# Softplus sum through PSUM on TensorE and DVE, and the router's small steps on GpSimd, in a four-layer kernel

## The diff under test

The logarithm is taken of 1 + e directly, by ScalarE's bias, and kept apart from e. GpSimd computes (e + 1) - 1 in one instruction. TensorE adds the logarithm and the negative of that value in PSUM, by products with an identity and a negative identity. DVE takes the minimum of this sum and zero, adds e, and in a second instruction adds max(x, 0), which gives the step size. Of the router's steps five go to GpSimd: the difference from the largest logit, the masked weights, the stored weights, the running count of the mask, and the row numbers for the sends. DVE sorts the slots straight into the rows that are sent, which become 140 words long instead of 136, and the token numbers come into those rows by DMA. The sends, the logarithm and the small steps have other places in the engines' programs.

```diff
 RT = 4
-ROUTE = 18
-ROW = D + 2 * TOP
+ROUTE, SIDE = 11, 5
+SLOTS = 2 * TOP
+ROW = D + SLOTS + TOP
 WGT = 2 * FF + FT + D
...
         du_s = carve(HALF, SEQ)
-        sp_e, sp_w, sp_t = carve(HALF, SEQ), carve(HALF, SEQ), carve(HALF, SEQ)
+        sp_e, sp_l, sp_t = [carve(HALF, SEQ) for _ in range(3)]
         yg = carve(HALF, SEQ)
...
         slot1_all, weight_all = late_carve(TILES, EXPERTS), late_carve(TILES, EXPERTS)
-        rows_c = late_carve(TILES, TOP)
         mask_sum = late_carve(EXPERTS)
...
         rb_b, r_bias = late_carve(EXPERTS), late_carve(EXPERTS)
-        ones_c, tri = late_carve(P), late_carve(P)
+        ones_c, tri, neg_ident = late_carve(P), late_carve(P), late_carve(P)
         logits, found = late_carve(RT, EXPERTS + TOP), late_carve(RT, EXPERTS + TOP)
-        top8, slots = late_carve(RT, 2 * TOP), late_carve(RT, 2 * TOP)
+        top8 = late_carve(RT, 2 * TOP)
         weight, mask, chosen, slot1 = [late_carve(RT, EXPERTS) for _ in range(4)]
...
         dbl_ps, dt_ps = bank(4, SEQ), bank(5, HALF, SEQ)
+        rest_ps = bank(5, HALF, SEQ)
         y_ps = [bank(6 + h, SEQ) for h in range(HALF)]
...
         sp_abs, sp_exp, sp_pos, sp_ln = [sem(f"softplus_{n}") for n in ("abs", "exp", "positive", "ln")]
-        sp_one, sp_back, sp_rest = sem("one_plus_exp"), sem("one_taken_back"), sem("log_rest_ready")
-        sp_capped, sp_log = sem("ln_capped"), sem("logarithm_ready")
+        sp_capped = sem("log_rest_capped")
+        sp_back, sp_sum = sem("one_taken_back"), sem("log_rest_ready")
         dt_done, du_done = sem("dt_ready"), sem("du_ready")
...
         lg_full, route_step, rexp_done = sem("logits_full"), sem("route_steps"), sem("router_exp")
+        side_step = sem("route_side_steps")
         rank_full, pay_x = sem("ranks_counted"), sem("rows_x_ready")
...
         N_MAM = 16 * 9
-        N_ROUT = 16 * 5
+        N_ROUT = 16 * 4
         N_CLEAR = 16 * (ALL_TILES // CLEAR)
...
             r_v = t["router_constants"]
-            sp.dma_start(rows_c.rearrange("p t k -> p (t k)"), r_v[:, 0:TILES * TOP]).then_inc(r_loaded, 16)
             sp.dma_start(mask_sum, r_v[:, TILES * TOP:TILES * TOP + EXPERTS]).then_inc(r_loaded, 16)
...
                     wait_apart(sp, sent, PER_PAIR * r)
+                sp.dma_start(pay[:, :, D + SLOTS:], r_v[:, bass.ds(RT * TOP * r, RT * TOP)].rearrange("p (t k) -> p t k", k=TOP)
+                             ).then_inc(pay_x, 16)
                 wait_apart(sp, x3_stored, 16 * (2 * r + 2))
...
             def in_proj_z(bb):
-                ge(pe, sp_pos, bb)
+                ge(pe, dt_done, bb)
                 for h in range(HALF):
...
                 last.then_inc(dt_full, 1)
+            def softplus_rest(bb):
+                pe.wait_ge(sp_ln, bb + 1)
+                pe.wait_ge(sp_back, bb + 1)
+                nc.tensor.matmul(rest_ps, neg_ident, sp_t, start=True, stop=False)
+                nc.tensor.matmul(rest_ps, ident, sp_l, start=False, stop=True).then_inc(sp_sum, 1)
...
-                pe.wait_ge(route_step, ROUTE * r + 6)
+                pe.wait_ge(route_step, ROUTE * r + 5)
+                ge(pe, side_step, SIDE * r)
                 nc.tensor.matmul(rank_ps, tri, mask, start=True, stop=False)
...
                 sum_states(b, j, 4)
+                if has_next:
+                    softplus_rest(b + 1)
                 if has_second:
...
             dt_proj(0)
+            softplus_rest(0)
             in_proj_u(1, 0)
...
             def body(p, has_prev, routes, sends, last):
-                batch(2 * p, 0, p - 1, has_prev, True, not last, routes, ROUTE * (p - 2) + 11 if sends else None)
+                batch(2 * p, 0, p - 1, has_prev, True, not last, routes, ROUTE * (p - 2) + 9 if sends else None)
                 batch(2 * p + 1, 1, p - 1, True, not last, not last, routes, ROUTE * (p - 1) + 1 if routes else None)
...
         def experts_pe(pe):
-            pe.wait_ge(route_step, ROUTE * LAST + 13)
+            pe.wait_ge(side_step, SIDE * LAST + 4)
             pe.wait_ge(hc_done, SCANS * BATCH)
...
-                act.wait_ge(sp_back, bb + 1)
-                nc.scalar.activation(sp_w, sp_w, ACT.Ln).then_inc(sp_ln, 1)
+                act.wait_ge(sp_exp, bb + 1)
+                nc.scalar.activation(sp_l, sp_e, ACT.Ln, bias=1.0).then_inc(sp_ln, 1)
...
             def router_exp(r):
-                act.wait_ge(route_step, ROUTE * r + 3)
+                act.wait_ge(side_step, SIDE * r + 1)
                 nc.scalar.activation(weight, weight, ACT.Exp).then_inc(rexp_done, 1)
...
                 decays(b, j, 4)
-                decays(b, j, 5)
                 if has_next:
                     softplus_ln(b + 1)
+                decays(b, j, 5)
                 decays(b, j, 6)
...
-            def cap_ln(bb):
-                dve.wait_ge(sp_ln, bb + 1)
-                nc.vector.tensor_tensor(sp_w, sp_w, sp_t, ALU.min).then_inc(sp_capped, 1)
+            def cap_rest(bb):
+                dve.wait_ge(sp_sum, bb + 1)
+                nc.vector.scalar_tensor_tensor(rest_ps, rest_ps, 0.0, sp_e, ALU.min, ALU.add).then_inc(sp_capped, 1)
+            def step_size(bb, j):
+                dve.wait_ge(sp_capped, bb + 1)
+                nc.vector.tensor_tensor(dt_s[j], rest_ps, dt_s[j], ALU.add).then_inc(dt_done, 1)
...
-            def below_largest(r):
+            def fill_top(r):
                 dve.wait_ge(route_step, ROUTE * r + 2)
-                nc.vector.tensor_tensor(weight, logits[:, :, 0:EXPERTS], top8[:, :, 0:1].to_broadcast([P, RT, EXPERTS]),
-                                        ALU.subtract).then_inc(route_step, 1)
                 nc.vector.memset(top8[:, :, TOP:], FOUND).then_inc(route_step, 1)
...
             def take_largest(r):
-                wait_apart(dve, route_step, ROUTE * r + 4)
+                wait_apart(dve, route_step, ROUTE * r + 3)
                 for i in range(RT):
...
             def find_mask(r):
-                dve.wait_ge(route_step, ROUTE * r + 5)
+                dve.wait_ge(route_step, ROUTE * r + 4)
                 nc.vector.tensor_tensor(mask, found[:, :, 0:EXPERTS], logits[:, :, 0:EXPERTS],
...
-            def masked_weight(r):
+            def weight_sum(r):
+                dve.wait_ge(side_step, SIDE * r + 2)
+                nc.vector.tensor_reduce(w_sum, chosen, AX.X, ALU.add).then_inc(route_step, 1)
+            def invert_sum(r):
                 dve.wait_ge(route_step, ROUTE * r + 6)
-                dve.wait_ge(rexp_done, r + 1)
-                nc.vector.tensor_tensor(chosen, mask, weight, ALU.mult).then_inc(route_step, 1)
-            def weight_sum(r):
-                dve.wait_ge(route_step, ROUTE * r + 7)
-                nc.vector.tensor_reduce(w_sum, chosen, AX.X, ALU.add).then_inc(route_step, 1)
-            def invert_sum(r):
-                dve.wait_ge(route_step, ROUTE * r + 8)
                 nc.vector.reciprocal(w_sum, w_sum).then_inc(route_step, 1)
-            def store_weight(r):
-                dve.wait_ge(route_step, ROUTE * r + 9)
-                nc.vector.tensor_tensor(weight_all[:, bass.ds(RT * r, RT), :], chosen,
-                                        w_sum.unsqueeze(2).to_broadcast([P, RT, EXPERTS]), ALU.mult).then_inc(route_step, 1)
...
                 nc.vector.tensor_tensor(slot1, rank_ps, mask, ALU.mult).then_inc(route_step, 1)
+                nc.vector.tensor_tensor(slot1_all[:, bass.ds(RT * r, RT), :], rank_ps, mask, ALU.mult).then_inc(route_step, 1)
                 nc.vector.tensor_reduce(mask_new, mask.rearrange("p t e -> p e t"), AX.X, ALU.add).then_inc(route_step, 1)
...
             def sort_slots(r):
-                dve.wait_ge(route_step, ROUTE * r + 12)
-                nc.vector.tensor_tensor(mask_sum, mask_sum, mask_new, ALU.add).then_inc(route_step, 1)
-                nc.vector.tensor_copy(slot1_all[:, bass.ds(RT * r, RT), :], slot1).then_inc(route_step, 1)
-                for i in range(RT):
-                    last = nc.vector.max(slots[:, i, :], slot1[:, i, :])
-                last.then_inc(route_step, 1)
-            def fill_rows(r):
-                dve.wait_ge(route_step, ROUTE * r + 15)
+                wait_apart(dve, route_step, ROUTE * r + 10)
                 if not (isinstance(r, int) and r == 0):
                     wait_apart(dve, sent, PER_PAIR * r)
-                nc.vector.tensor_copy(pay[:, :, D:D + TOP], slots[:, :, 0:TOP]).then_inc(route_step, 1)
-                nc.vector.tensor_copy(pay[:, :, D + TOP:], rows_c[:, bass.ds(RT * r, RT), :]).then_inc(route_step, 1)
-                nc.vector.tensor_scalar(pay_i, slots[:, :, 0:TOP], -1.0, None, ALU.add).then_inc(route_step, 1)
+                for i in range(RT):
+                    last = nc.vector.max(pay[:, i, D:D + SLOTS], slot1[:, i, :])
+                last.then_inc(route_step, 1)
...
                 if sends and j == 0:
-                    fill_rows(r - 1)
+                    sort_slots(r - 1)
                 scan(b, j, 2)
```

(160 more changed lines are left out.)

## What the kernel has to compute

```python
def _mamba(x, ...):                       # D_INNER 256, D_STATE 16, DT_RANK 8
    xin, z = jnp.split(jnp.einsum('bld,ed->ble', x, in_proj_w), 2, axis=-1)
    xc = jax.nn.silu(_causal_depthwise_conv(xin, conv_w, conv_b))
    dt, Bm, Cm = jnp.split(jnp.einsum('bld,ed->ble', xc, x_proj_w), [8, 24], axis=-1)
    dt = jax.nn.softplus(jnp.einsum('blr,dr->bld', dt, dt_proj_w) + dt_proj_b)
    A = -jnp.exp(A_log)
    y = _selective_scan(xc, dt, A, Bm, Cm, D)   # dA = exp(dt*A), dBu = dt*u*B, h = dA*h + dBu, y = sum(h*C) + u*D
    return jnp.einsum('bld,ed->ble', y * jax.nn.silu(z), out_proj_w)

def _L1_ffn_ref(x, keys, w1, b1, w2, b2, rw, rb):   # 16 experts, top 4
    diff = x[:, :, None, :] - keys
    logits = -jnp.sum(diff * diff, axis=-1) + jnp.einsum('bld,ed->ble', x, rw) + rb
    topv, topi = jax.lax.top_k(logits, 4)
    w = jax.nn.softmax(topv, axis=-1)
    ...
```

## Baseline

| | |
|---|---|
| time, median of 3 | 3476.95 us (3476.12 to 3484.95) |
| the profiled execution's own time | 3478.0 us |
| its span | 3476.2 us |
| PE busy | 2789.0 us (80%) |
| DVE busy | 2473.6 us (71%) |
| ACT (ScalarE) busy | 1875.9 us (54%) |
| POOL (GpSimd) busy | 1784.3 us (51%) |

### Its profile

How to read it: one execution, slowest core, us unless ns; L and a number is a source line. 1 busy time by engine, 2 the same in 40 slices (tenths; PEclk the granted TensorE clock), 3 DMA queues, 4 the chain that set the end, 5 groups by cost and what they waited for, 6 DMA issues and landing times. The chain is left out here.

```text
span 3476.2 us, 63689 instructions
## 1 busy us (share of the span) xinstructions
PE 2789.0 (80%) x17755; PEld 2205.2 (63%) x17850; DVE 2473.6 (71%) x4901; ACT 1875.9 (54%) x4680; POOL 1784.3 (51%) x1502
## 2 busy tenths in 40 slices
PE   6889889998799999957777777777776299999950
PEld 4666666666588888745555555555555199999950
DVE  3666666666623243359998999899999477777779
ACT  3665665656544444357666666566665055555530
POOL 1121111111144354358899999889999344444431
PEclk9999999999999999979999999898988599999975
DMA  9222222222000000023343343234333422222235
GB/s 239 82 81 81 81 81 81 81 81 81 1 1 0 0 0 0 0 113 152 124 164 118 119 167 122 116 124 163 118 120 121 150 62 62 64 63 63 65 105 166
DMA packets 261188, 314.17 MB, mean 90 GB/s; under 512 B 23519, under 2 KB 230507, under 8 KB 252816
## 3 DMA queue, kind: packets, MB, share of 16 engines
q1 hardware_dynamic: 244240, 278.90, 24.5%
q0 software_dynamic: 16896, 34.64, 2.9%
HBM read 192.80 MB, written 113.31 MB: 88 GB/s over the span
## 5 line engine op out<-in xcount | busy, mean ns | idle before, releaser
L883 PE MATMUL ps<-arena,cst 128*128 128x256 f32 x2048 | 564.0, 424 | 239.2 <-DVE arena L1500 238.2
L883 PEld LDWEIGHTS ps<-arena,cst 128*128 128x128 f32 x2048 | 410.2, 208 | 375.1 <-DVE arena L1500 319.2
L1964 POOL TENSOR_TENSOR arena<-arena 128x1024 f32<-128x1024 f32 x256 | 598.3, 2358 | 24.5 <-DVE ps L1490 16.6
L1490 DVE TENSOR_TENSOR_SCAN ps<-ps,arena 128x1024 f32<-128x1024 f32 x256 | 585.6, 2287 | 27.0 <-POOL arena L1964 24.8
L1284 ACT ACTIVATE arena<-ps,arena 128x128 f32<-128x128 f32 x1088 | 310.5, 369 | 321.5 <-PE ps L999 321.5
L2053 POOL DMA_INDIRECT results<-arena x272 | 272.9, 1003 | 316.8 <-DVE arena L1778 192.1
L1223 ACT ACTIVATE ps<-arena 128x255 f32<-128x255 f32 x1024 | 426.0, 462 | 0.8
L1860 POOL TENSOR_TENSOR qT<-arena 128x512 fp32r<-128x512 f32 x64 | 81.5, 1274 | 560.5 <-ACT arena L1053 560.5
L1059 ACT ACTIVATE arena<-ps,arena 128x128 f32<-128x128 f32 (+1 forms) x1024 | 346.4, 429 | 20.8 <-DVE arena L1326 20.8
L999 PE MATMUL ps<-arena 128*128 128x128 f32 x2176 | 294.2, 279 | 40.4 <-DVE arena L1754 38.6
L1326 DVE TENSOR_REDUCE arena<-ps 128x4 f32<-128x512 f32 (+1 forms) x256 | 245.0, 957 | 104.4 <-PE ps L670 95.5
(11 more groups left out here) (206 smaller groups left out, 5482.7 us busy)
## 6 DMA issues: line engine op xcount, KB each, us to landing
arena<-bc_rows SPq DMA_DIRECT2D x64, 2048.0 KB, 7.9
gathered<-arena SPq DMA_DIRECT2D x130, 544.0 KB, 6.5
arena<-gathered SPq DMA_DIRECT2D x272, 68.0 KB, 1.8
arena<-results SPq DMA_DIRECT2D x16, 1024.0 KB, 5.3
results<-arena POOLq DMA_INDIRECT x272
arena<-L_attn_x SPq DMA_DIRECT2D x32, 128.0 KB, 2.2
x_tok<-arena SPq DMA_DIRECT2D x32, 128.0 KB, 2.0
late<-x_tok SPq DMA_DIRECT2D x16, 256.0 KB, 2.7
```

Of the source, the lines that this page charges most:

```text
L883: last = nc.tensor.matmul(y_ps[h], ident, hc[q % RING_OUT][:, s, :], start=False, stop=quad == QUADS - 1 and s == SG - 1)
L1490: nc.vector.tensor_tensor_scan(dA_ps[q % 2].rearrange("p s l -> p (s l)"), dA_ps[q % 2].rearrange("p s l -> p (s l)"), dBu[q % RING_IN].re ...
L1964: nc.gpsimd.tensor_tensor(dBu[q % RING_IN], b_all[j][:, SG * quad:SG * (quad + 1), :], du_s[:, h, :].unsqueeze(1).to_broadcast([P, SG, SEQ ...
```

## Measured

Slower: a run takes 0.75% more time than it did.

The kernel after took 3513.01 us (median of 4, 3512.31 to 3515.05) against 3478.51 us for the kernel before in the same comparison, a ratio of 1.0075 with a 95% interval of 1.0042 to 1.0107. A second comparison, with 12 and 23 runs, gave 1.0053 (1.0030 to 1.0076), which is 19 us. The kernel before is not one number: its 23 runs there lie between 3476 and 3512 us.

What follows compares the result with a forecast made beforehand. DVE and GpSimd together were taken to bound the state-space stage: near 66 us each a pair, about 71 with waits against near 75, saving 60 us over some 15 pairs, less 1 or 2 in the tail: 3418 us, between 3370 and 3462.

Steps and rivals of the forecast that it cites:

- The small steps on GpSimd: In the state-space stage, GpSimd gains five small steps, about 1.5 us a pair of batches.
- TensorE's products: In the state-space stage, two 512-column products a batch, about 2 us, for which TensorE has room.
- DVE's two new instructions: Softplus on DVE: four 128x512 instructions a pair, priced like the old minimum (0.89 us each), 3.5 us in all.
- The tail: After the scans, the last router chain runs behind GpSimd's sends and gives back 1 or 2 us.
- the size of the relief: State-space stage, per pair: GpSimd loses 9 us and gains about 1.5; DVE falls by about 5; both need near 66.
- the sum: State-space stage: a pair takes about 71 us, 4 less than before; over some 15 pairs that is 60 us.
- The waits: DVE in the state-space stage: 4 to 6 us of waits a pair allowed beside the 5 it has now.
- the warning: Round trip GpSimd, TensorE, DVE, GpSimd stops both engines over 4.5 us a batch: pair 77 us, kernel 3507; slower 0.08.

## Afterwards

### Why the prediction was wrong

**The outcome.** The forecast was 3418 us, faster with a chance of 0.88, from pairs of batches of 71 us instead of about 75. The kernel became slower by a ratio of 1.0053 (1.0030 to 1.0076; in a first comparison 1.0075), and a pair took 76.1 us against 75.7.

**The main cause.** The change turned work into waiting. Over twelve pairs of batches with their routers, in one trace of each kernel, DVE's busy time fell from 70.7 to 67.0 us a pair and its waits rose from 4.6 to 8.7; GpSimd's busy time fell from 68.3 to 63.0 us a pair, and it stood 92.2 us in all, 3.8 a batch, for DVE's step size. The length of a batch is now set by a round through both engines: DVE's step size, then on GpSimd the product of step size and input, five input blocks, two or three sends and the inverse deviation of the layer norm (16.9 us in the even batch from 2437 us, read instruction by instruction), then on DVE the normalisation of the previous batch and scans 2 to 6 with a wait of 1.6 us for TensorE (19.5 us), and the next step size. Two moves within an engine's order show it, each with the same instructions. With the step size placed 3.5 us earlier in DVE's order the pair took 70.3 us, GpSimd's wait for it fell from 92.2 to 21.1 us, and the kernel took 3436.8 us, a ratio of 0.9817 to the kernel before against 1.0053. Of the 5.8 us 3.3 are waits of DVE; the other 2.5 are DVE's busy time, where the router's mask fell from 3.37 to 0.55 us as it met another part of GpSimd's program. With the inverse deviation one input block earlier on GpSimd the pair took 73.8 us and the ratio was 0.9944, with both engines' busy time unchanged.

**What the clock adds.** Pairs are also longer where TensorE is granted less clock, and no run holds the clock fixed. With the softplus half alone five pairs at 0.98 took 72.6 to 72.7 us and five at 0.89 took 77.4 to 79.8, with DVE's busy time at 68.6 to 68.8 us in all but the last. The kernel after never had a pair above 0.93, and the one with the earlier step size had seven at 0.98 or more, so its gain holds a share of clock. The round is left when that is set aside: four pairs at 0.95 took 69.3 to 71.0 us with the earlier step size, six at 0.93 took 72.6 to 73.7 with the earlier inverse deviation, and four at 0.93 took 75.2 in the kernel after. The two may be linked, as in the batch read TensorE stood idle for 3.33 us behind DVE's wait and its clock then was 0.50 for some 6 us; that the one brings the other is not shown.

**Right: most prices.** The small steps on GpSimd cost 229 to 326 ns each, 1.4 us a pair against 1.5 forecast; TensorE's products 2.1 us a batch against 2; DVE's two new instructions 0.70 and 0.67 us, priced at 0.89. The tail was forecast to lose 1 or 2 us and gained 1.9.

**Wrong: the size of the relief.** GpSimd's busy time was to fall by about 7.5 us a pair and fell by 5.3. One instruction accounts for it: e + 1 - 1 with two additions takes 1.94 us for 128x512, 2.6 us a pair more than the multiply-and-add forms of the kernel before, which took 0.64 and 0.62 us. DVE was to fall by 5 and fell by 3.6, because the one router step left there with both inputs in SBUF, the 128x64 mask, went from 1.07 to 3.37 us.

**Wrong: the sum, and this is the step that failed.** The waits were forecast at 4 to 6 us a pair beside the 5 that DVE already had, and 4.1 more were measured, so that term was right. But its own terms, 66 us of work, 5 of old waits and 4 to 6 of new ones, make 75 to 77 us, which is what was measured. The text wrote 71, as if one of the two wait terms were not there. That step made a gain of 60 us out of none, and the ways in which a round would eat it were left to a chance of 0.08.

**Half right: the warning.** The prediction's strongest way to the other side was a round GpSimd, TensorE, DVE, GpSimd that makes a pair take 77 us and the kernel 3507. The pair and the time nearly came so, and a round it is, but its slow leg is another. In the batch read, GpSimd's part of the rest, (e + 1) - 1, ended at 2465.39 us, before TensorE was through with the sum of block 4 (2467.90), and DVE waited 1.6 us for the products that form the rest. The leg from the step size to the inverse deviation, which cost up to 3.1 us of waiting, was not in the text.

**Not seen: the batches without sends.** The first four batches, which have no sends, went from 128.0 to 141.6 us, 13.6 of the 18.7 us by which the stretch from the first scan to the last grew. So most of the measured loss lies here and not in the pairs with sends. In the kernel after DVE waited there as follows:

```profile
DVE ps L1520 <- PE ps L879: 7.4, 4, 3.1
DVE ps L1504 <- ACT ps L1237: 7.0, 6, 2.0
```

TensorE's sum (L879) and the decays of ScalarE (L1237), where block 5 now stands behind the logarithm and its table loads of 1.28 us each, hold DVE for 14.4 us, where before it waited 1.9 us for ScalarE and not at all for such a sum. With the softplus half alone these four batches took 137.2 us, with the router half alone 127.1, so most of it comes with the softplus half. The size is uncertain by some 5 us, since the kernel before with longer rows alone took 132.9 us there; how much is ScalarE's order and how much TensorE's was not separated. A part goes with the clock: the second pair of them took 65.9 us in the kernel before and 67.9 with the inverse deviation earlier, both at a granted clock of 1.00, and 72.5 us in the kernel after at 0.91, as again in its second trace (72.6).

**Neither half is the culprit.** With the router half alone (the old softplus put back) the ratio to the kernel before was 0.9993 (0.9961 to 1.0026), with the softplus half alone (the new softplus in the kernel before) 0.9990 (0.9963 to 1.0016). With the router half, sends stand ahead of the inverse deviation, and GpSimd itself is full (busy 69.9 us of a pair of 76.3, with 3.5 more of gaps at sends); with the softplus half, GpSimd can't start a batch before DVE's scan 6. Together they make the leg both start late and run long; that this adds up to the 19 us is a reading of the two legs and not shown: the pairs with sends are only 0.45 us longer than before, and no run removed the sends from the leg alone.

**What is not shown to be the change's.** 17.5 of the 34.3 us between the first two traces lay ahead of the first scan. Rows of 140 words alone left the time at a ratio of 0.9997 (0.9975 to 1.0019), although in that trace the first scan came at 1549 us, the latest of all. Its place moves with the stretches in which TensorE is granted half its clock: they make 105 of the first 1500 us in the trace of the kernel before, 123 in that of the kernel after and 140 in that with longer rows. The kernel before was traced in one of its fastest runs (3478 us of 3476 to 3512). Why the stretches fall as they do was not tried.

### What to carry to other kernels

When two engines are both near full and hand work to each other once a round, add up each engine's load, but also the round itself: from the instruction that releases the partner, through all that the partner does in order before it releases you. Here 3.6 us of busy time a pair taken off one engine and 5.3 off the other shortened nothing, while the releasing instruction moved forward by 3.5 us past independent work was worth some 80 us, a share of it in held time and clock. And write the waits and the busy time of one round in a column and add them before naming the result.

### What the runs showed of the hardware that was not expected

A 128x64 tensor_tensor on DVE with both inputs in SBUF took 3374 ns on average in the kernel after, 1065 ns in the kernel before, and 547 ns with the step size moved, at the same size. In one batch of the kernel after it ran from 2484.66 to 2488.03 us, and GpSimd's two input blocks from 2483.30 to 2487.94: it ended when they did. It is shown as busy, so a saving that is read off DVE's busy time contains time that is GpSimd's. The Trainium skill, page "SBUF — State Buffer", section "SBUF: two separate sides", says that a DVE operation with two SBUF inputs and a GpSimd operation that reads SBUF exclude each other for a whole instruction; the trace agrees, and here the wait lasted through two GpSimd instructions in a row.

GpSimd's tensor_scalar on 128x512 took 1939 ns with two additions (1957 ns with the softplus half alone) and 643 or 617 ns with a multiplication and an addition.

The kernel before, unchanged, ranged from 3476 to 3518 us over 20 runs on one chip, its mean granted clock from 0.927 in the fastest to 0.911 in the slowest. A single trace of each kernel would have booked 17.5 us of granted clock to the change.
